# A reordered first stage, GpSimd sums of key features, and masks by bank

## The chip, the cores and the metric

The kernel runs on one core of a Trainium2 chip. The metric is the device time of one execution in microseconds. The times shown come from three runs; one more execution was taken with the profiler.

## The reference

The input x has 16 batches of 256 tokens with 128 features, f32. Both branches read the same normalised input.

```
xn  = (x - mean) / sqrt(var + 1e-5)
q, k = elu(xn @ Wq.T) + 1, elu(xn @ Wk.T) + 1        # 16 heads of 8
v   = xn @ Wv.T
kv, k_sum = sum over tokens of k*v and k, per batch and head
att = (q . kv) / (q . k_sum + 1e-6) @ Wo.T
e   = argmax(xn @ centroids.T)                       # one of 8 experts per token
alpha = sigmoid(affinity of e)
y   = xn' + relu(LN_e(xn') @ w1[e].T + b1[e]) @ w2[e].T + b2[e]   # xn' is the token's row
out = x + att + alpha * y + (1 - alpha) * xn'
```

The feature map elu(a) + 1 equals relu(a) + exp(-relu(-a)), a sum of two terms. The kernel computes these two terms apart.

## The kernel before

The 4096 tokens are 32 tiles of 128 tokens, two tiles to a batch. Each engine has its own instruction list in the order of the code, and semaphores tie the lists together; nothing is planned at run time apart from the expert and the tile of each step, which engines read from `word`. The program has these stages.

**First stage** (lines 258 to 270, 410 to 425, 512 to 520, 740 to 752). x is loaded in pieces: four tiles, four tiles, then the chunks of 12 and 12 (`CHUNK` = 0, 8, 20, 32). SP issues the loads of the affinity and value weights between them. For each chunk DVE takes the statistics of every tile (`statistics`), the variance (`moments`), waits for ACT's square root (`sqrt_of`), and refines the reciprocal root (`rsqrts`). Each of these short steps needs the result of the one before, so `step` puts one instruction of other work, the generator `filling`, between them. While the first chunk's moments run, the filling is the statistics of the second chunk, which wait for its load. The tiles are then normalised in groups of four: three by ACT, one by DVE (`XN_ACT` = 3). PE transposes a group (`transpose_x`), ACT copies it to `xnT`, PE multiplies it with the value and centroid weights (`values`), and ACT copies that to `v_all` (`copy_v`).

**Choice and positions** (lines 854 to 864). DVE chooses the expert of each token, 24 tiles and then 8 (`CHOOSE`), PE counts ranks, and DVE turns them into positions, into comparisons of tile (`hot_tiles`) and lane (`hot_lanes`), all in bf16. PE's 32 token products (`tokens`, line 536) invert the order, and DVE writes the indices (`slot_tokens`) and the words of the steps (`words`).

**Early keys** (lines 575 to 582). Meanwhile PE projects keys and ACT makes the two terms of the features of batches 0 to 5 (`K_EARLY`): relu into `feat_k`, exp into `k_exp`. PE multiplies each term with the values, two products for each tile and term, f32 (`keys_values_early`, line 560), summed in PSUM; three batches share a bank. The token products stand in PE's list behind batch 4.

**Late keys** (lines 584 to 588, 883 to 890). For batches 6 to 15 DVE adds the terms (`features_k`) and PE multiplies once. Two banks take turns, so each product of batch b waits until DVE has masked batch b - 2 (`mask_kv`). GpSimd meanwhile gathers rows of the sorted tokens by indirect DMA, paced by `k_ready`. DVE ends with `owners` and the scaling of the first three gathered tiles.

**Steps** (lines 641 to 660, 951 to 967). 39 expert steps: PE turns a row tile, multiplies with w1 (line 629) and w2 (line 637); ACT applies the bias and relu; DVE applies the norm's weights and adds the result into the row. Every third step carries a part of one of 12 attention batches.

**End** (lines 661 to 670, 972 to 985). Attention batches 12 to 15 are pipelined over PE, ACT and DVE, while SP reads the scattered rows back in eight pieces (`y_back`). DVE then adds the eight pieces to x, each of which SP stores.

## Time and profile before

| what | value |
|---|---|
| three runs | 186.24, 188.2, 188.57 us; median 188.2 |
| profiled execution, its own time | 184.78 us |
| its span in the trace | 183.0 us |
| PE busy | 145.4 us (79%) |
| DVE busy | 113.0 us (62%) |
| ACT busy | 108.9 us (60%) |
| GpSimd busy | 68.3 us (37%) |
| DMA | 26.15 MB, mean 143 GB/s |

The span runs from the first to the last instruction of the trace, and 1.8 us of the execution lie around it. Busy shares are means over stages with different limits; PE's tasks are pipelined, so a busy PE is not PE at its peak.

### The profile page before, as it was taken

Reading aid. Unit: us, or ns where it says so; the run is one execution under the profiler, and the core shown is the slowest. Engines: PE = TensorE matmul, PEld = TensorE weight load, DVE = VectorE, ACT = ScalarE, POOL = GpSimd, SP = SyncE. Lnnn points to the kernel's source line nnn. Section 1 sums busy time; section 2 is a strip of 40 time slices with the busy share of each in tenths; the row PEclk is TensorE's granted clock in tenths of the full one; section 3 lists DMA queues with packets and bytes.
Section 4 is the critical chain, followed back from the end, with each engine's and each line's share of the span. In section 5 each row is a group of like instructions: output and inputs, shape, how many; then the busy total and the mean of one; then the engine's idle time right before and its main releaser. Section 6 shows DMA issues by size and latency. Waiting matters only on the chain. (4 is left out here: it accounts for less than half of the span.)

```text
span 183.0 us, 4677 instructions
## 1 busy us (share of the span) xinstructions
PE 145.4 (79%) x1130; PEld 134.8 (74%) x1130; DVE 113.0 (62%) x422; ACT 108.9 (60%) x331; POOL 68.3 (37%) x93
## 2 busy tenths in 40 slices
PE   0026977799967389999999999999999999986710
PEld 0025967799966178988989898898988988965510
DVE  3488131995654646756767567676665756547783
ACT  8556999872453176586576756766567575446200
POOL 7500000000364227777778764343343434442000
PEclk9999999999999999999999999999999999999995
DMA  4995000091082125556554454433544334102978
GB/s 133 325 408 231 0 0 2 0 401 75 12 230 79 30 72 153 162 143 171 146 166 150 134 169 147 139 115 110 149 134 149 114 115 140 36 29 62 309 265 309
DMA packets 15145, 26.15 MB, mean 143 GB/s; under 512 B 2704, under 2 KB 7312, under 8 KB 14992
## 3 DMA queue, kind: packets, MB, share of 16 engines
q1 hardware_dynamic: 13072, 21.59, 35.8%
q0 software_dynamic: 2048, 4.26, 8.3%
q8 instruction: 10, 0.16, 0.4%
q14 instruction: 15, 0.12, 0.2%
HBM read 19.49 MB, written 6.36 MB: 141 GB/s over the span
## 5 line engine op out<-in xcount | busy, mean ns | idle before, releaser
L461 ACT ACTIVATE hT<-bank,b 128x128 f32<-128x128 f32 x156 | 44.6, 368 | 31.5 <-PE bank L629 31.5
L343 POOL DMA_INDIRECT rows<-z_rows,token_at x32 | 30.8, 962 | 60.3 <-DVE token_at L827 41.2
L351 POOL DMA_INDIRECT y_rows_out<-rows,token_at x32 | 31.3, 979 | 36.7 <-DVE rows L941 34.3
L629 PE MATMUL bank<-zT,w_now 128*128 128x128 f32 x312 | 41.7, 276 | 0.8 <-DVE zT L928 0.6
L637 PE MATMUL bank<-w,hT 128*128 x312 | 41.4, 276 | 0.6 <-ACT hT L461 0.6
L629 PEld LDWEIGHTS bank<-zT,w_now 128*128 128x128 f32 x312 | 37.9, 191 | 1.8 <-DVE zT L928 1.8
L637 PEld LDWEIGHTS bank<-w,hT 128*128 128x128 f32 x312 | 38.1, 192 | 1.0 <-issue 1.0
L928 DVE TENSOR_SCALAR zT<-xn,ln_g,ln_b 128x128 f32 x39 | 14.7, 377 | 15.9 <-issue 13.2
L499 PE MATMUL bank<-ident,xn 128*128 128x128 f32 x32 | 7.0, 363 | 14.1 <-DVE xn L731 14.1
L941 DVE SCALAR_TENSOR_TENSOR rows<-y_own,weight,rows 128x128 f32 x39 | 13.6, 349 | 5.3 <-DVE y_own L935 2.8
L499 PEld LDWEIGHTS bank<-ident,xn 128*128 128x128 f32 x32 | 5.3, 192 | 14.7 <-issue 12.8
L467 ACT ACTIVATE xn<-bank 128x128 f32<-128x128 f32 x32 | 8.7, 273 | 8.8 <-PE bank L623 6.5
L623 PE MATMUL bank<-ident,scaled 128*128 128x128 f32 x32 | 9.4, 295 | 5.7 <-DVE scaled L922 4.6
L508 PE MATMUL bank<-cent_wv,xnT 128*128 128x136 f32 x64 | 12.2, 342 | 2.1 <-ACT v_all L407 2.1
L508 PEld LDWEIGHTS bank<-cent_wv,xnT 128*128 128x128 f32 x64 | 10.8, 244 | 2.7 <-issue 2.6
L623 PEld LDWEIGHTS bank<-ident,scaled 128*128 128x128 f32 x32 | 4.5, 141 | 10.4 <-DVE scaled L922 7.4
L397 ACT ACTIVATE xn<-x,shift,rstd 128x128 f32<-128x128 f32 x24 | 10.0, 484 | 3.4 <-DVE shift L725 3.4
L436 ACT ACTIVATE k_neg<-bank 128x256 f32<-128x256 f32 x16 | 6.2, 387 | 9.3 <-PE bank L550 8.9
L896 DVE SCALAR_TENSOR_TENSOR feat_q<-bank,k_exp 128x256 f32<-128x256 f32 x16 | 6.8, 425 | 7.4 <-ACT k_exp L451 7.3
L935 DVE TENSOR_TENSOR y_own<-bank,b 128x128 f32<-128x128 f32 x39 | 11.2, 286 | 0.3 <-issue 0.3
L600 PE MATMUL bank<-kv_all,feat_q 128*128 128x144 f32 x64 | 10.6, 288 | 0.9 <-DVE feat_q L896 0.9
L616 PE MATMUL bank<-wo,headsT 128*128 128x128 f32 x64 | 10.0, 278 | 0.6 <-DVE x L916 0.6
(119 smaller groups left out, 236.1 us busy)
## 6 DMA issues: line engine op xcount, KB each, us to landing
w_now<-in_w1T SPq DMA_DIRECT2D x39, 256.0 KB
z_rows<-xn SPq DMA_DIRECT2D x4, 528.0 KB, 5.1
w<-in_w2T SPq DMA_DIRECT2D x1, 2048.0 KB, 10.3
feat_k<-y_rows_out SPq DMA_DIRECT2D x8, 256.0 KB, 5.2
out<-x SPq DMA_DIRECT2D x8, 256.0 KB, 2.4
x<-in_x SPq DMA_DIRECT2D x2, 768.0 KB, 6.0
x<-in_x SPq DMA_DIRECT2D x2, 256.0 KB, 3.0
b<-in_b SPq DMA_DIRECT2D x1, 512.0 KB, 5.9
```

Source lines behind the costliest of these rows:

```text
L343: g.indirect_dma_start(out=rows[:, t, :], out_offset=None, in_=z_dram, in_offset=bass.IndirectOffsetOnAxis(ap=token_at[:, t:t + 1], axis=0 ...
L351: g.indirect_dma_start(out=y_dram, out_offset=bass.IndirectOffsetOnAxis(ap=token_at[:, t:t + 1], axis=0), in_=rows[:, t, 0:D], in_offset=None,
L461: last = a.activation(hT[:, par, c * P:(c + 1) * P], bank[2 + par][:, c * P:(c + 1) * P], ACT.Relu, bias=b1[:, c, bass.ds(e, 1)])
L499: last = t_.transpose(bank[gr % 2][:, j * P:(j + 1) * P], xn[:, gr * TG + j, 0:D], ident[:, :])
L508: last = t_.matmul(bank[2 + b % V_BANKS][:, j * (E + D):(j + 1) * (E + D)], xnT[:, t * P:(t + 1) * P], cent_wv[:, :], start=True, stop=True)
L600: mm = t_.matmul(num_bank(b)[:, j * KVW:(j + 1) * KVW], feat_q[:, par, j * P:(j + 1) * P], kv_all[:, b, :], start=True, stop=True)
L623: t_.transpose(bank[ZT][:, 0:P], scaled[:, t % TURN, :], ident[:, :]).then_inc(turn_done, 1)
L629: last = t_.matmul(bank[2 + par][:, c * P:(c + 1) * P], w1_now[:, s % W1_RING, c * P:(c + 1) * P], zT[:, par, :], start=True, stop=True)
L637: last = t_.matmul(bank[y_bank(s)][:, 0:D], hT[:, par, c * P:(c + 1) * P], w2[:, bass.ds(e * (FC * D) + c * D, D)], start=(c == 0), stop=( ...
L928: v_.tensor_scalar(zT[:, par, :], one(rowsT, tile), ln_g[:, bass.ds(e, 1)], ln_b[:, bass.ds(e, 1)], ALU.mult, ALU.add).then_inc(zt_ready, 1)
L935: v_.tensor_tensor(y_own[:, par, :], bank[y_bank(s)][:, 0:D], b2[:, bass.ds(e * D, D)], ALU.add).then_inc(y_own_ready, 1)
L941: v_.scalar_tensor_tensor(one(rows, tile), y_own[:, par, :], weight[:, par, :], one(rows, tile), ALU.mult, ALU.add)\
```

## The change

The first stage is reordered. The filling of the first chunk's moments and root steps is empty, the statistics of chunk 1 follow DVE's normalising of chunk 0, and those of chunk 2 fill chunk 1. ACT loads the table of the square root by a small activation ahead of its long copy, and takes three, two or one of four tiles, by chunk. The x loads are issued ahead of the weights. The choice of experts is made in 16, 12 and 4 tiles. GpSimd adds the two feature terms of batches 0 to 5, and PE multiplies the sum once. All key-value products go three batches to a bank, and DVE masks a bank at a time; the last two masks go into the first step. `owners` and the scaling of the first three tiles move into the key features, the first two turns and the first query projection into PE's key loop. At the end the rows are read back in four pieces, and DVE adds them between the last attention batches.

```diff
-    XN_ACT = 3
-    CHOOSE = (0, 24, 32)
+    XN_ACT = (3, 2, 1)
+    CHOOSE = (0, 16, 28, 32)
-        RANKS, TOKENS, KV_EARLY, KV_LATE = 7, 4, 5, (7, 4)
+        RANKS, TOKENS, KV = 7, 4, (5, 6, 7, 4, 5, 6)
@@ sync: first loads, and the rows read back
                 load_x(X_FIRST if c == 0 else CHUNK[c], CHUNK[c + 1]).then_inc(x_in[c], 16)
-                if c == 0:
-                    sp.dma_start(cent_wv[:, 0:E], cent_dram).then_inc(cent_wv_in, 16)
-                    sp.dma_start(cent_wv[:, E:E + D], wv_dram).then_inc(cent_wv_in, 16)
+            sp.dma_start(cent_wv[:, 0:E], cent_dram).then_inc(cent_wv_in, 16)
+            sp.dma_start(cent_wv[:, E:E + D], wv_dram).then_inc(cent_wv_in, 16)
...
-            for c in range(PIECES):
-                part = slice(c * TP, (c + 1) * TP)
+            for c in range(PIECES // 2):
+                part = slice(2 * c * TP, 2 * (c + 1) * TP)
                 sp.dma_start(y_back[:, part, :], y_t[:, part, :]).then_inc(y_in[c], 16)
@@ gpsimd, ahead of the gathers
+            for b in range(K_EARLY):
+                pool.wait_ge(k_exp_ready, b + 1)
+                two = feat_k[:, TB * b:TB * (b + 1), :].rearrange("p j d -> p (j d)")
+                g.tensor_tensor(two, two, k_exp[:, b % K_BANKS, :], ALU.add).then_inc(k_summed, 1)
@@ scalar, first stage
+            act.wait_ge(rows_ready, 1)
+            a.activation(warm[:, :], lane_row[:, 0:1], ACT.Sqrt)
             expand_lanes()
             sqrt_of(0)
             normalise(0)
             normalise(1)
-            for gr in range(NG + LAG):
+            copy_xnT(0)
+            copy_xnT(1)
+            sqrt_of(1)
+            copy_v(0)
+            copy_v(1)
+            normalise(2)
+            normalise(3)
+            for gr in range(2, NG + LAG):
                 if gr < NG:
                     copy_xnT(gr)
-                if (gr + 2) * TG in CHUNK[:-1]:
-                    sqrt_of(CHUNK.index((gr + 2) * TG))
-                    if (gr + 2) * TG == CHUNK[-2]:
-                        a.activation(warm[:, :], mean[:, 0:1], ACT.Exp, scale=0.0)
+                if gr == 3:
+                    sqrt_of(2)
+                    a.activation(warm[:, :], mean[:, 0:1], ACT.Exp, scale=0.0)
...
-                wait_for(act, kv_early, min(b - K_BANKS + 1, K_EARLY))
+                wait_for(act, k_summed, min(b - K_BANKS + 1, K_EARLY))
@@ tensor, keys
             def keys_values_early(b):
-                pe.wait_ge(k_exp_ready, b + 1)
-                wait_for(pe, v_copied, b + 1)
+                pe.wait_ge(k_summed, b + 1)
                 at = b % KV_PER_BANK * KVW
                 for j in range(TB):
-                    for part, feat in enumerate((feat_k[:, TB * b + j, :], k_exp[:, b % K_BANKS, j * P:(j + 1) * P])):
-                        last = t_.matmul(bank[KV_EARLY + b // KV_PER_BANK][:, at:at + KVW], feat, v_all[:, TB * b + j, E:E + KVW],
-                                         start=(j == 0 and part == 0), stop=(j == TB - 1 and part == 1))
+                    last = t_.matmul(bank[KV[b // KV_PER_BANK]][:, at:at + KVW], feat_k[:, TB * b + j, :], v_all[:, TB * b + j, E:E + KVW],
+                                     start=(j == 0), stop=(j == TB - 1))
...
             def keys_values(b):
                 pe.wait_ge(k_ready, b - K_EARLY + 1)
-                wait_for(pe, kv_ready, b - KV_BANKS + 1 if b >= K_EARLY + KV_BANKS else 0)
+                if b >= 12:
+                    pe.wait_ge(kv_ready, (b // KV_PER_BANK - 3) * KV_PER_BANK)
...
             def turn_rows(t):
                 pe.wait_ge(scaled_ready, t + 1)
+                pe.wait_ge(k_ready, NB - K_EARLY)
...
+            pe.wait_ge(index_ready, 1)
+            for i in range(K_EARLY + K_BANKS - 1, NB + KV_LAG):
+                if i < NB:
+                    project_k(i)
+                if i - KV_LAG >= K_EARLY:
+                    keys_values(i - KV_LAG)
+                if i >= NB + KV_LAG - 2:
+                    turn_rows(i - (NB + KV_LAG - 2))
+                if i == NB + KV_LAG - 2:
+                    project_q(0)
@@ vector, first stage
-            filling = statistics(1)
-            moments(0, filling)
-            for c in range(NCH):
-                rsqrts(c, filling)
-                finish(filling)
-                filling = normalise(c)
-                if c + 1 < NCH:
-                    moments(c + 1, filling)
-                finish(filling)
-                filling = statistics(c + 2)
+            moments(0, nothing)
+            rsqrts(0, nothing)
+            finish(normalise(0))
+            finish(statistics(1))
+            filling = statistics(2)
+            moments(1, filling)
+            rsqrts(1, filling)
+            finish(normalise(1))
+            finish(filling)
+            moments(2, nothing)
+            rsqrts(2, nothing)
+            finish(normalise(2))
@@ vector, late keys
-            for i in range(K_EARLY, NB + KV_LAG + 1):
-                if i < NB:
-                    features_k(i)
-                if i < K_EARLY + K_EARLY // KV_PER_BANK:
-                    mask_kv_early(i - K_EARLY)
-                if i - KV_LAG - 1 >= K_EARLY:
-                    mask_kv(i - KV_LAG - 1)
-            owners()
+            for b in range(K_EARLY, NB):
+                features_k(b)
+                if b == K_EARLY:
+                    mask_kv(0)
+                    mask_kv(1)
+                if b == K_EARLY + 1:
+                    owners()
+                if b == 12:
+                    mask_kv(2)
+                if b >= NB - TURN:
+                    scale(b - (NB - TURN))
+            mask_kv(3)
@@ vector, first step
+                if s == 0:
+                    mask_kv(4)
+                    mask_kv(5)
@@ vector, end
+            def add_rows(c):
+                part = slice(c * TP, (c + 1) * TP)
+                dve.wait_ge(y_in[c // 2], 16)
+                dve.wait_ge(base_ready, (c + 1) * TP // TB)
+                v_.tensor_tensor(x[:, part, :], x[:, part, :], y_back[:, part, :], ALU.add).then_inc(summed, 1)
...
                 if 0 <= b - 3 - IN_STEPS and b - 3 < NB:
                     add_attention(b - 3)
-
-            for c in range(PIECES):
-                part = slice(c * TP, (c + 1) * TP)
-                dve.wait_ge(y_in[c], 16)
-                dve.wait_ge(base_ready, (c + 1) * TP // TB)
-                v_.tensor_tensor(x[:, part, :], x[:, part, :], y_back[:, part, :], ALU.add).then_inc(summed, 1)
+                if i >= 4:
+                    add_rows(2 * i - 8)
+                    add_rows(2 * i - 7)
+            add_rows(6)
+            add_rows(7)
```

## Rows read from the trace of the kernel before

**Rows 1.** The busy windows: us, busy us of each engine, clock, DMA share, GB/s.

```profile
62.50:150.00 87.50, 83.99 (x695) 78.70 (x696) 56.62 (x216) 57.21 (x200) 46.60 (x48) 1.00 0.46 138
```

**Rows 2.** Timeline, first stage: start us, us, engine, line, operation; brackets: idle before.

```profile
2.10 3.62 ACT L402 ACTIVATE lane_neg<-lane_row 128x4096 bf16<-128x4096 bf16 x1
2.79 1.02 SPq L256 DMA_DIRECT2D x<-in_x  x2
8.05 0.29 DVE L683 BATCH_NORM_STATS2 stats<-x 128x6 f32<-128x128 f32 x1 [2.31 <-DMA x<-in_x]
10.80 0.15 DVE L725 SCALAR_TENSOR_TENSOR shift<-mean,rstd 128x8 f32<-128x8 f32 x1
15.85 0.15 DVE L725 SCALAR_TENSOR_TENSOR shift<-mean,rstd 128x12 f32<-128x12 f32 x1
```

**Rows 3.** Timeline of ACT, one group of four tiles, and the last value copies.

```profile
25.77 0.58 ACT L388 ACTIVATE xnT<-bank 128x512 f32<-128x512 f32 x1
26.25 1.26 ACT L397 ACTIVATE xn<-x,shift,rstd 128x128 f32<-128x128 f32 x3
27.40 0.66 ACT L407 ACTIVATE v_all<-bank 128x272 f32<-128x272 f32 x2
27.96 0.60 ACT L388 ACTIVATE xnT<-bank 128x512 f32<-128x512 f32 x1
31.80 1.78 ACT L407 ACTIVATE v_all<-bank 128x272 f32<-128x272 f32 x4
```

**Rows 4.** Timeline from the choice of experts to the token products.

```profile
34.85 0.42 ACT L440 ACTIVATE k_exp<-k_neg 128x256 f32<-128x256 f32 x1
35.09 0.23 DVE L784 TENSOR_TENSOR chosen<-rank_e,first 128x64 bf16<-128x64 f32 x1
36.37 0.41 PE L560 MATMUL bank<-v_all,k_exp 128*128 128x144 f32 x2
36.61 0.41 PE L560 MATMUL bank<-v_all,feat_k 128*128 128x144 f32 x2
38.69 0.69 DVE L810 TENSOR_TENSOR tile_hot<-tile_start,hi 128x1024 bf16<-128x1024 bf16 x1
40.42 2.49 DVE L820 TENSOR_TENSOR lane_neg<-lane_neg,lo_neg 128x1024 bf16<-128x1024 bf16 x4
42.81 4.18 PE L536 MATMUL bank<-tile_val,lane_neg 128*128 128x64 bf16 x32
```

**Rows 5.** Timeline, GpSimd's first instructions and DVE's copy beside them.

```profile
1.31 0.81 DVE L741 COPY tile_start<-start_row 128x1024 bf16<-128x1024 bf16 x1 [1.31 <-POOL start_row L305]
1.51 0.75 POOL L308 MEMSET before<- 128x128 bf16 x1
2.42 0.29 POOL L310 TENSOR_SCALAR_AFFINE_SELECT ident<-ident 128x128 f32<-128x128 f32 x1 [0.16 <-POOL before L308]
4.62 0.21 POOL L327 MEMSET ones<- 128x128 bf16 x1
```

**Rows 6.** Timeline from the end of the tokens to the first expert product.

```profile
46.81 0.63 PE L550 MATMUL bank<-wk,xnT 128*128 128x128 f32 x4
48.13 0.40 DVE L868 SCALAR_TENSOR_TENSOR feat_k<-bank,k_exp 128x256 f32<-128x256 f32 x1
48.46 0.58 DVE L875 TENSOR_TENSOR kv_all<-bank,head_mask 128x432 f32<-128x432 f32 x1
60.35 0.19 DVE L848 SCALAR_TENSOR_TENSOR row_pos<-ex_f,step_pos 128x39 f32<-128x39 f32 x1
64.30 1.13 PE L629 MATMUL bank<-zT,w_now 128*128 128x128 f32 x8
```

**Rows 7.** Last step and end: timeline, then windows of 1 us.

```profile
162.72 1.15 PE L637 MATMUL bank<-w,hT 128*128 x8 [0.56 <-ACT hT L461]
175.03 4.90 DVE L985 TENSOR_TENSOR x<-x,feat_k 128x512 f32<-128x512 f32 x8
175.00:176.00 1.00, 0.00 (x0) 0.00 (x0) 1.00 (x3) 0.00 (x0) 0.00 (x0) 1.00 0.31 119
```

More of the change, by code:

```diff
@@ L168, in linear_attention_and_routed_experts @@
         gather_in = [sem(f"gather_in{i}") for i in range(AHEAD)]
-        y_in = [sem(f"y_in{c}") for c in range(PIECES)]
+        y_in = [sem(f"y_in{c}") for c in range(PIECES // 2)]
         summed = sem("summed")
@@ L199, in linear_attention_and_routed_experts, with chunk_of @@
         block = ctx.enter_context(nc.Block())
+        def chunk_of(t):
+            return [t < end for end in CHUNK[1:]].index(True)
         def wait_for(eng, s, n):
@@ L388, in copy_xnT @@
                 a.activation(xnT[:, gr * TG * P:(gr + 1) * TG * P], bank[gr % 2][:, :], ACT.Copy).then_inc(xnT_ready, 1)
-            def chunk_of(t):
-                return [t < end for end in CHUNK[1:]].index(True)
             def normalise(gr):
                 act.wait_ge(rstd_ready, chunk_of(gr * TG) + 1)
-                for t in range(gr * TG, gr * TG + XN_ACT):
+                for t in range(gr * TG, gr * TG + XN_ACT[chunk_of(gr * TG)]):
                     last = a.activation(xn[:, t, 0:D], x[:, t, :], ACT.Identity, bias=shift[:, t:t + 1], scale=rstd[:, 0, t:t + 1])
@@ L582, in _ @@
                     tokens()
-            pe.wait_ge(index_ready, 1)
-            for i in range(K_EARLY + K_BANKS - 1, NB + KV_LAG):
-                if i < NB:
-                    project_k(i)
-                if i - KV_LAG >= K_EARLY:
-                    keys_values(i - KV_LAG)
             def project_q(b):
@@ L643, in _ @@
             steps = Steps(pe)
-            turn_rows(0)
-            turn_rows(1)
             for s in range(NSTEP + 1):
-                if (b := batch(s, 0)) is not None:
+                if (b := batch(s, 0)):
                     project_q(b)
@@ L890, in _, with mask_kv @@
-            owners()
+            def mask_kv(g):
+                some = slice(g * KV_PER_BANK, min((g + 1) * KV_PER_BANK, NB))
+                n = some.stop - some.start
+                if some.stop <= K_EARLY:
+                    dve.wait_ge(kv_early, some.stop)
+                else:
+                    dve.wait_ge(kv_done, some.stop - K_EARLY)
+                v_.tensor_tensor(kv_all[:, some, :], bank[KV[g]][:, 0:n * KVW].rearrange("p (b c) -> p b c", c=KVW),
+                                 head_mask[:, :].unsqueeze(1).to_broadcast([P, n, KVW]), ALU.mult).then_inc(kv_ready, n)
@@ L946, in _ @@
             dve.wait_ge(own_ready, 2)
-            for t in range(TURN):
-                scale(t)
             steps = Steps(dve)
```

33 lines of the change are left out of this document (12 added, 21 removed).

## The prediction

> **What bounds the kernel now.** The busy windows come first. From 62.5 to 150 us the expert steps keep PE at 96% busy [rows 1], and the change only takes one query projection out of their first one. So they are a block of fixed length, and what decides is when the block starts (first expert product at 64.30) and what comes after it. Ahead of it I read the timeline engine by engine, looking at the idle time in brackets. Four places matter. (a) DVE sits 2.31 us waiting for x in the middle of the statistics of the first chunk, because a statistic of the second chunk stands in its queue [rows 2]. (b) From 18 to 31 us ACT is the pace: a group of four tiles costs it a copy, three normalised tiles and two value copies, and the copies of xnT start 2.19 us apart (25.77, 27.96) [rows 3]. (c) From the choice of experts (35.3) to the token sum (42.8) two chains race: DVE's, whose last link is the lane comparison that starts at 40.42, and PE's, which has five batches of keys ahead of the token products. The token products could use the first quarter of the lanes at about 41.05 and begin at 42.81, so PE ends last there by 1.76 us [rows 4]. (d) From 46.81 to 64.30, 17.5 us, keys go round PE, ACT and DVE, and then owners and scaling follow [rows 6]. At the end DVE adds the expert rows in 4.90 us after everything else, and the DMA engines are only 31% busy while it starts [rows 7].
>
> **Part 1, first stage.** Without the interleaved statistics the first chunk's moments run on from 5.6: about 1 us to the variance (6.6), 0.25 for the root, 1.3 for the Newton step: scales at 8.1 where they came at 10.95 [rows 2]. The root needs its table and the end of ACT's lane copy; the warming load takes the place of the one at the start, so the lane copy ends near 5.95, ahead of 6.6: no cost. SP now issues both x chunks some 1 us earlier (the first of them went out at 2.79 [rows 2], behind two small loads) and the value weights last; 64 KB behind 2 MB of x should land near 9, and the first value product comes near 11.8, so that costs nothing (cover gone: each us of lateness is one). Groups 0 and 1 then take ACT to 12.3. DVE does the 12 statistics after its own tiles (8.7 + 2.5), moments 1.35, root 0.25, Newton 1.6 as before: scales of chunk 1 at 14.5 against 16.0. Transposes of group 2 start near 15.4 (before 18.1), the copy of group 3 near 19.6 (21.9), then the root and the exp table load, copy of group 4 near 23.1 (25.77). For the last three groups ACT normalises one tile instead of three; a tile is 0.4 of the 2.19, so ACT needs 1.4 and PE about 1.5 [rows 3]: the last value copy ends near 29.4, where it ended at 33.6 [rows 3]. DVE's choice of 12 tiles now has to go between the last copies, 1.6 us, plus 0.45 and 1.25 for the four last tiles: experts chosen at 31.8 against 35.32. **Gain 3.5** (2 if chunk 1 or the value weights come late, 4.5 if ACT and PE overlap better).
>
> **Part 2, early keys.** Per batch four of eight products go. A pair starts 0.24 after the pair before it, so 0.49 a batch, 2.4 us over the five batches ahead of the tokens [rows 4]. But DVE's chain allows only 1.76 of it: tokens at 5.73 after the choice instead of 7.49. In place of the products stands a GpSimd sum of two 128x256 f32 tiles. No row shows one. Nearest from below is an affine select of 128x128, one read and one write, 0.29; an iota or memset only writes. From above: a memset of 128x128 took 0.75 with DVE's bf16 copy running and 0.21 alone, a factor 3.6 [rows 5]; with 0.7 for the sum alone that is 2.5. I take **0.7** (twice the elements of the select and a second read; nearer to the undisturbed row, since most sums run beside f32 work). The Trainium skill (GPSIMD Engine Reference, Performance versus the Vector engine) gives 4497 ns for 2048 elements, by proportion an estimate of 0.56 us; the sum below would be the same. ACT gives one early batch each 0.83 (three instructions), so sums of up to 0.8 never queue. Sums 0 to 3 are over 3.3 us after the choice, before DVE's bf16 work (38.69, 3.37 after it) [rows 4]. Sum 4 falls into that bf16 work, and the token products stand behind its batch on PE. If DVE and GpSimd take turns, a sum costs the lanes its own 0.7 and waits for at most one DVE instruction. I take 1.0 for this, tokens at 6.7 after the choice. **Gain 0.8** (bounds +1.8 with no contention, -1.4 with both starving). Sum 5 has 4 us of token products to hide in. GpSimd's own queue: behind the sums stand only the gathers, which need the token index of 47.4, so the sums delay nobody there. The z stores wait for the weights of the choice and go 3.5 earlier, far ahead of the index.
>
> **Part 3, late keys and the start of the steps.** Let T be the end of the token products (before 46.8). PE: projection 8 and early batch 5, 0.95. DVE: token indices and words as before, 1.4; features 6, two masks, features 7: 0.42 each, masks 0.5 [rows 6], to T+3.1. Owners now stands here, 1.55, with features 8 to 15 queued behind it; PE waits for features 8 at T+5.1. That is the price; then three batches share a bank and no mask stands between products, so PE runs eleven pieces of 0.49 (keys 8 to 14, projections 12 to 15) to T+10.5. ACT's 0.85 a batch and DVE's 0.42 fit beneath 0.98. Turn 0, query projection 0, keys 15, turns 1 and 2: 1.9. First expert product at T+12.5 instead of T+17.5. Of the 5.0, about 1.6 is owners off the end, 1.5 the scaling and turns, the rest the mask round trips. Gathers 2 to 6 are paced by the features and come before their scaling. Masks of groups 4 and 5, 0.9, now stand ahead of query features 0, which wait for ACT at that time anyway: nothing; uncovered they cost 0.9 once. **Gain 5.0** (3 to 5.5). The steps: 0.
>
> **Part 4, the end.** DVE's row sums, 0.6 each, go between the last attention adds: two pairs before the last add, which then comes 0.7 later, two pairs after: end near 178.2 against 179.9. The DMA engines, which the stores fill from 177 on, can give back only the slack of the two us before, 1.4 at 31% busy [rows 7]. Four reads of 512 KB instead of eight of 256: the first pieces land later, near 171.5, still before 172.5 where DVE asks. **Gain 1.5** (0.5 to 2.2).
>
> **Sum.** 3.5 + 0.8 + 5.0 + 1.5 = 10.8. Against the profiled execution's own 184.8 that is 174.0; the median of the runs shown, 188.2, is 3.4 higher, and I carry that over: **177.4**.
>
> **Rivals.** *Forecast as above*, 0.55, own range 175.5 to 179.
> *The sums starve* (0.18). DVE's bf16 instructions from tile comparison to lanes run back to back for 4.2 us [rows 4], and if GpSimd gets nothing until they end, as the memset in [rows 5] waited, sum 4 is ready 8.3 after the choice, batch 4 on PE at 8.85: tokens 3.1 late, 2.1 worse than taken: **179.5**. Against it: the small gaps between instructions may do. The Trainium skill (GPSIMD Engine Reference, Key points) says that GpSimd's memory ports contend with DVE instructions in a two-port mode or with two inputs from SBUF; by that rule this is the case to expect, and the memset agrees with it.
> *The first stage gives little* (0.12): chunk 1 gains only 1.5 at its scales, and if that, not ACT's lighter groups, carries to the end, part 1 is worth 1.5: **179.4**.
> *The late keys keep their round trips* (0.08): owners and the waits on all ten features hold PE, part 3 worth 2: **180.4**.
> *The last stage and contention are better than taken* (0.04): **175**.
> *Slower* (0.02): GpSimd's sum is several times dearer. From 1 us a sum, five of them end after DVE's lanes, and each 0.1 more moves the tokens by 0.5. With sums of p us the tokens start 5p + 0.6 after the choice instead of 6.7: at 3.5 all 10.8 and a little more are gone (188.8), at 4.2 it is **192.3**, the point from which it counts as slower. It speaks against this that even the disturbed memset gives 2.5.
> *The matmuls saved are hidden anyway* (0.01): the halved products give only what DVE allows; this is already in part 2. If nothing else works either: 188.
>
> **Range and chances.** Lowest bounds of the gains add up to 5, highest to 14; taking both ends of single parts but not all at once: 173.5 to 181.5. What this measurement can tell from no change is 2%, 3.8 us: faster is below 184.4. Two weak parts at once still lie below it. Faster 0.94, within 0.04, slower 0.02.
>
> **What would show it.** Step 1: DVE's scale of chunk 0 near 8.1, last value copy near 29.4. Step 2: the GpSimd sums at 0.7, their length beside the lane comparison, and what released the first token product (lanes: forecast; keys: starving). Step 3: first expert product 12.5 after the end of the tokens, PE idle once before keys 8. The steps themselves, from the first expert product at 64.30 to the last that starts at 162.72 [rows 7], still 98.4 us; if they lengthen, the gain is given back there and the forecast is wrong. Step 4: row sums ending near 1.7 earlier relative to the last step, and no 31% window.

## The result and the profile after

The changed kernel needs 173.01 us (median of 10 runs, 172.23 to 174.43) where the kernel before needs 186.82 in 10 runs of its own (185.85 to 188.57). The ratio is 0.926, 95% interval 0.922 to 0.930: 13.8 us faster. The forecast was 177.4 with a range of 173.5 to 181.5, so the time lies 0.5 below the range. Executions of one kernel fall into a faster and a slower state, and the ratios here compare those in the faster one. The profiled execution needed 172.27 against 184.78, 12.5 less, and its span 170.5 against 183.0, also 12.5 less.

First the page of the profile of the changed kernel: the granted clock of TensorE in 40 slices, in tenths of full speed, and the group of the new GpSimd sums.

```profile
PEclk9999699997899999999999999999999999999995
...
L361 POOL TENSOR_TENSOR feat_k<-feat_k,k_exp 128x256 f32<-128x256 f32 x6 | 5.0, 825 | 23.8 <-ACT k_exp L451 23.3
```

The mean of 825 ns mixes five sums of 0.73 to 0.80 us with a last one of 1.24.

Then its timeline (start us, us, engine, line, operation), with the marks that the sum used. They answer to [rows 2], [rows 3], [rows 4], [rows 6] and [rows 7].

```profile
8.26 0.17 DVE L738 SCALAR_TENSOR_TENSOR shift<-mean,rstd 128x8 f32<-128x8 f32 x1
14.43 0.15 DVE L738 SCALAR_TENSOR_TENSOR shift<-mean,rstd 128x12 f32<-128x12 f32 x1
15.59 0.63 PE L510 MATMUL bank<-ident,xn 128*128 128x128 f32 x4 [1.95 <-DVE xn L744]
16.06 1.48 PE L519 MATMUL bank<-cent_wv,xnT 128*128 128x136 f32 x8
17.33 1.06 PE L510 MATMUL bank<-ident,xn 128*128 128x128 f32 x4
18.18 2.01 PE L519 MATMUL bank<-cent_wv,xnT 128*128 128x136 f32 x8
18.43 0.60 ACT L395 ACTIVATE xnT<-bank 128x512 f32<-128x512 f32 x1 [0.24 <-PE bank L510]
21.53 0.60 ACT L395 ACTIVATE xnT<-bank 128x512 f32<-128x512 f32 x1
...
29.67 0.19 DVE L800 TENSOR_TENSOR chosen<-rank_e,first 128x32 bf16<-128x32 f32 x1
36.42 2.48 DVE L836 TENSOR_TENSOR lane_neg<-lane_neg,lo_neg 128x1024 bf16<-128x1024 bf16 x4
37.24 4.16 PE L547 MATMUL bank<-tile_val,lane_neg 128*128 128x64 bf16 x32 [1.83 <-DVE lane_neg L836]
...
53.67 1.12 PE L634 MATMUL bank<-zT,w_now 128*128 128x128 f32 x8
...
152.00 1.15 PE L642 MATMUL bank<-w,hT 128*128 x8 [0.57 <-ACT hT L472]
```

| stretch | before | after | gain | forecast |
|---|---|---|---|---|
| start to the choice of experts (end of its last row) | 35.32 | 29.86 | 5.5 | 3.5 |
| choice to the first token product | 7.49 | 7.38 | 0.1 | 0.8 |
| token products, to the key projection behind them | 4.00 | 3.98 | 0 | 0 |
| from there to the first expert product | 17.49 | 12.45 | 5.0 | 5.0 |
| steps, first w1 to last w2 product | 98.42 | 98.33 | 0.1 | 0 |
| last w2 product to the end of the span | 20.28 | 18.50 | 1.8 | 1.5 |

Two stretches came as worked out, almost to the tenth. One gave 2.0 more than its term and 1.0 more than its upper bound, and the GpSimd sums gave nearly nothing. The stretches give 1.7 more than was forecast. The other 2.7 of the miss are not in the trace; they come from the difference between the median and the profiled time.

### The profile page after: what moved, and what is told of

Same layout as the page of the kernel before. It is cut to its first block and busy times, and to the rows that moved or that the text cites. A ratio compares the mean times of both kernels' runs of the same rounds, so it can differ in the third digit from the quotient of the medians.

```text
span 170.5 us, 4623 instructions
## 1 busy us (share of the span) xinstructions
PE 141.3 (83%) x1106; PEld 131.8 (77%) x1106; DVE 118.0 (69%) x430; ACT 104.5 (61%) x322; POOL 72.9 (43%) x99
## 5 line engine op out<-in xcount | busy, mean ns | idle before, releaser
L960 DVE SCALAR_TENSOR_TENSOR rows<-y_own,weight,rows 128x128 f32 x39 | 13.6, 349 | 5.7 <-issue 3.2
L510 PE MATMUL bank<-ident,xn 128*128 128x128 f32 x32 | 6.3, 331 | 11.9 <-ACT xn L401 9.9
L361 POOL TENSOR_TENSOR feat_k<-feat_k,k_exp 128x256 f32<-128x256 f32 x6 | 5.0, 825 | 23.8 <-ACT k_exp L451 23.3
L510 PEld LDWEIGHTS bank<-ident,xn 128*128 128x128 f32 x32 | 4.8, 175 | 12.4 <-issue 10.3
L519 PE MATMUL bank<-cent_wv,xnT 128*128 128x136 f32 x64 | 10.9, 324 | 0.4 <-ACT v_all L411 0.4
L519 PEld LDWEIGHTS bank<-cent_wv,xnT 128*128 128x128 f32 x64 | 10.0, 228 | 0.6 <-issue 0.6
L561 PE MATMUL bank<-wk,xnT 128*128 128x128 f32 x64 | 10.3, 293 | 0.0
```

The lines of the kernel that those rows point to most:

```text
L510: last = t_.transpose(bank[gr % 2][:, j * P:(j + 1) * P], xn[:, gr * TG + j, 0:D], ident[:, :])
L519: last = t_.matmul(bank[2 + b % V_BANKS][:, j * (E + D):(j + 1) * (E + D)], xnT[:, t * P:(t + 1) * P], cent_wv[:, :], start=True, stop=True)
L561: last = t_.matmul(bank[b % K_BANKS][:, j * P:(j + 1) * P], xnT[:, t * P:(t + 1) * P], wk[:, :], start=True, stop=True)
L960: v_.scalar_tensor_tensor(one(rows, tile), y_own[:, par, :], weight[:, par, :], one(rows, tile), ALU.mult, ALU.add)\
```

## The experiments

Each kernel was timed against the kernel before on the same chip. A difference of 1 us between two of them is at the edge of what the ratios can tell, so the stretches of each profile are read beside them. The ratios of e5_pe_late, e6_filling_back, e7_sums_at_end and e8_three_sums_owners, timed together, have intervals more than twice as wide as the changed kernel's, and all but that of e7_sums_at_end overlap it: for these the profile decides, and it is one execution of each. The last four columns are stretches of the table above: start to the choice, choice to the first token product, end of the token products to the first expert product, last w2 product to the end. The changed kernel is there twice (changed, e9_after_again) and differs from itself by 0.3 in the choice and 0.5 in the end, so differences of that size say nothing.

| kernel | time, us | ratio to before (95%) | span | choice | to tokens | late keys | end |
|---|---|---|---|---|---|---|---|
| changed | 173.01 | 0.926 (0.922 to 0.930) | 170.5 | 29.86 | 7.38 | 12.45 | 18.50 |
| e1_two_products | 173.72 | 0.932 (0.928 to 0.937) | 171.1 | 29.82 | 7.50 | 12.74 | 18.57 |
| e2_first_stage_only | 181.52 | 0.974 (0.968 to 0.980) | 179.7 | 29.81 | 7.50 | 19.54 | 20.28 |
| e3_act_three_tiles | 176.27 | 0.946 (0.941 to 0.950) | 173.9 | 32.84 | 7.39 | 12.69 | 18.67 |
| e4_three_sums | 171.14 | 0.920 (0.914 to 0.925) | 169.4 | 29.53 | 6.37 | 12.38 | 18.78 |
| e5_pe_late | 174.10 | 0.934 (0.920 to 0.948) | 173.0 | 31.93 | 7.38 | 12.43 | 18.94 |
| e6_filling_back | 174.99 | 0.941 (0.928 to 0.953) | 174.5 | 33.61 | 7.40 | 12.57 | 18.61 |
| e7_sums_at_end | 175.76 | 0.945 (0.932 to 0.957) | 174.0 | 30.62 | 7.39 | 13.28 | 20.36 |
| e8_three_sums_owners | 171.22 | 0.923 (0.911 to 0.934) | 168.3 | 29.54 | 6.37 | 11.49 | 18.61 |
| e9_after_again | 172.38 | 0.927 (0.922 to 0.932) | 170.9 | 29.54 | 7.39 | 12.46 | 19.01 |
| e10_best_again | 170.88 | 0.919 (0.913 to 0.924) | 168.5 | 29.54 | 6.37 | 11.49 | 18.81 |
| e11_warm_pe | 171.56 | 0.922 (0.917 to 0.927) | 168.5 | 29.51 | 6.37 | 11.51 | 18.62 |

### What the GpSimd sums are worth: e1_two_products and e4_three_sums

```diff
 # e1_two_products: range(0) and b < 0; e4_three_sums: range(3) and b < 3
-            for b in range(K_EARLY):
+            for b in range(3):
                 pool.wait_ge(k_exp_ready, b + 1)
...
-                wait_for(act, k_summed, min(b - K_BANKS + 1, K_EARLY))
+                wait_for(act, kv_early, min(b - K_BANKS + 1, K_EARLY))
...
-                pe.wait_ge(k_summed, b + 1)
+                if b < 3:
+                    pe.wait_ge(k_summed, b + 1)
+                else:
+                    pe.wait_ge(k_exp_ready, b + 1)
...
+                    parts = (feat_k[:, TB * b + j, :],) if b < 3 else (feat_k[:, TB * b + j, :], k_exp[:, b % K_BANKS, j * P:(j + 1) * P])
```

> The changed kernel with the early keys of before: no GpSimd sums, PE multiplies both terms of batches 0 to 5. Theory (the saved products are eaten): without the sums DVE's small steps and comparisons lose the 1.4 us by which they were stretched, so its lanes start 5.1 after the choice again, and PE becomes the last to arrive at the token products, 7.5 after the choice instead of 7.4. The time stays within 0.5 us of the changed kernel (about 173.2). Rival (the forecast's second step was right, the sums are worth 0.8 or more): tokens 8.2 after the choice or later, 174 or more.

> The changed kernel with GpSimd sums for batches 0 to 2 alone and two products per tile for 3 to 5. Theory (the sums stretch DVE): the sums end before DVE's last small steps and the bf16 comparisons, so at most one of the three stretched instructions stays; PE has 1.0 more to do ahead of the tokens, which start 6.4 to 6.7 after the choice instead of 7.4: 0.7 to 1.0 faster than the changed kernel, 172.1. Rival (PE or DVE is late for another reason): no gain, 173 or more.

Without any sum the kernel needs 173.72, and its token products start 7.50 after the choice instead of 7.38: within 0.12 of each other. The time is 0.7 above the changed kernel's 173.01 (by the ratios 1.2) where 0.5 was allowed; the rival's 174 and its 8.2 after the choice did not come. What took the place of the 1.76 that PE gave up stands in DVE's timeline. The changed kernel, GpSimd's six sums, the fifth and the sixth by themselves, and the DVE instructions beside them:

```profile
30.12 5.49 POOL L361 TENSOR_TENSOR feat_k<-feat_k,k_exp 128x256 f32<-128x256 f32 x6 [23.31 <-ACT k_exp L451]
33.52 0.73 POOL L361 TENSOR_TENSOR feat_k<-feat_k,k_exp 128x256 f32<-128x256 f32 x1
34.37 1.24 POOL L361 TENSOR_TENSOR feat_k<-feat_k,k_exp 128x256 f32<-128x256 f32 x1
32.71 0.72 DVE L818 TENSOR_SCALAR pos_up<-pos 128x32 f32<-128x32 f32 x1
33.56 0.74 DVE L820 SCALAR_TENSOR_TENSOR lo_neg<-pos_up,pos 128x32 bf16<-128x32 f32 x1
34.33 0.69 DVE L826 TENSOR_TENSOR tile_hot<-tile_start,hi 128x1024 bf16<-128x1024 bf16 x1
35.06 0.83 DVE L827 TENSOR_SCALAR tile_val<-tile_hot,part_no 128x1024 bf16<-128x1024 bf16 x1
```

The kernel with two products, DVE's same instructions:

```profile
32.67 0.18 DVE L823 TENSOR_SCALAR pos_up<-pos 128x32 f32<-128x32 f32 x1
32.98 0.18 DVE L825 SCALAR_TENSOR_TENSOR lo_neg<-pos_up,pos 128x32 bf16<-128x32 f32 x1
33.20 0.69 DVE L831 TENSOR_TENSOR tile_hot<-tile_start,hi 128x1024 bf16<-128x1024 bf16 x1
33.93 0.49 DVE L832 TENSOR_SCALAR tile_val<-tile_hot,part_no 128x1024 bf16<-128x1024 bf16 x1
```

The step that makes `pos_up` takes 0.72 instead of 0.18, the one that makes `lo_neg` 0.74 instead of 0.18, the bf16 product with `part_no` 0.83 instead of 0.49. That is 1.44 in sum, and the lane comparison starts 6.56 after the choice instead of 5.11. The first two of the three, 1.10 of the 1.44, are small steps ahead of the bf16 comparisons. `lo_neg` starts 0.04 behind the fifth sum and ends at 34.30, just after that sum (34.25): DVE waited for the rest of it. The comparison of the tiles, with two bf16 inputs from SBUF, starts at 34.33 and takes 0.69 with and without the sums; here it is the sixth sum, begun 0.04 later, that takes 1.24 where the other five take 0.73 to 0.80. So in these rows the two engines hold each other up, and the one that began first keeps its time. Spans on POOL are rough, but all six profiles with six sums have 0.73 in the median and 1.23 to 1.24 for the longest. The sums are not starved: they start 0.85 apart, as ACT delivers the batches.

With three sums they are over before these steps begin. GpSimd's sums and PE's first token products of that kernel:

```profile
29.80 2.49 POOL L361 TENSOR_TENSOR feat_k<-feat_k,k_exp 128x256 f32<-128x256 f32 x3 [22.97 <-ACT k_exp L451]
...
35.90 1.29 PE L547 MATMUL bank<-tile_val,lane_neg 128*128 128x64 bf16 x9
```

No DVE instruction is stretched, the lanes start 5.11 after the choice again, PE arrives last, and the tokens start 6.37 after the choice: 1.0 earlier. The time is 171.14, below the expected 172.1; the span is 1.1 less than the changed kernel's, 0.3 of it from an earlier choice. The theory of the stretched steps held, its rival fell.

### What the first stage is worth: e2_first_stage_only

```diff
 # the kernel before, with XN_ACT, CHOOSE, the x loads, and ACT's and DVE's first stage of the change
-    XN_ACT = 3
-    CHOOSE = (0, 24, 32)
+    XN_ACT = (3, 2, 1)
+    CHOOSE = (0, 16, 28, 32)
...
```

> The kernel before with the first stage of the change alone (loads, square root table, order of ACT and DVE, tiles by chunk, choice in three parts). Theory (the first term was mis-sized): experts chosen near 29.9 and everything behind shifted by 5.4: 181.4 against 186.8. Rival (the forecast's 3.5, the rest comes from a stage behind): 183.3. Third: the gain shrinks behind the choice, above 184.

The choice comes at 29.81, as in the changed kernel, so the 5.5 belongs to the first stage alone. The time, 181.52 against 186.14, is 4.6 less (the ratio 0.9735 makes it 4.9). In the profiled execution only 3.3 of the 5.5 arrive: the late keys take 19.54 instead of 17.49. The granted clock stands at 0.50, that is 1.2 GHz, from about 42.0 to 45.4 and again from 59.0 to 62.4 us, and a key projection takes 1.06 in the first of these stretches instead of 0.61. Of the 2.05, 1.7 are lost by the first product that waits for DVE's mask (6.33 after the end of the tokens instead of 4.67), and 0.4 from the first turn to the first expert product. The third case, above 184, did not come.

### ACT's share: e3_act_three_tiles

```diff
-    XN_ACT = (3, 2, 1)
+    XN_ACT = (3, 3, 3)
```

> The changed kernel, but ACT normalises three of four tiles in every chunk. If ACT is the pace of the first stage, as the forecast read it, groups 5 to 7 come 2.2 apart instead of 1.42 and the choice comes 2.5 to 3.5 later: 175.5 to 176.5. If PE's rate is what made the stage faster than forecast and ACT has slack, the choice moves by less than 1 us: below 174.

The choice comes 3.0 later and the kernel needs 3.3 more. ACT's copies of xnT in the last groups of this kernel stand 2.18 apart, as in [rows 3], where the changed kernel has 1.42 (21.53, 22.95):

```profile
23.00 0.59 ACT L395 ACTIVATE xnT<-bank 128x512 f32<-128x512 f32 x1
25.18 0.60 ACT L395 ACTIVATE xnT<-bank 128x512 f32<-128x512 f32 x1
```

ACT is the pace of the last groups, as the forecast read it.

### PE's share, and the failed price: e5_pe_late

```diff
             for gr in range(NG):
                 transpose_x(gr)
+                if gr in (2, 3):
+                    for _ in range(4):
+                        t_.matmul(bank[7][:, 0:P], ident[:, :], ident[:, :], start=True, stop=True)
```

> The changed kernel with four more f32 products of 128x128 into an unused bank behind the transposes of group 2 and of group 3, about 1.0 us of PE each. The forecast priced PE's work of these groups at the slow rows (2.0 us for eight value products) where it ran at the fast ones. If that is the failed step, PE stands on the path here: the copy of group 3 comes 1.0 later, the choice of experts 1.2 to 2.0 later, and the kernel needs 174.3 to 175. If ACT alone sets the pace, the extra products hide and the choice moves by less than 0.4: 173.2.

The choice came 2.07 later, and the span is 2.5 longer; the median of its four runs, 174.10, does not tell it from the changed kernel (the interval of its ratio is 5.1 us wide). PE and then ACT in this kernel:

```profile
15.66 1.09 PE L510 MATMUL bank<-ident,xn 128*128 128x128 f32 x4 [1.73 <-DVE xn L747]
16.54 1.91 PE L527 MATMUL bank<-ident 128*128 128x128 f32 x8
19.85 0.60 PE L510 MATMUL bank<-ident,xn 128*128 128x128 f32 x4
...
20.49 0.60 ACT L395 ACTIVATE xnT<-bank 128x512 f32<-128x512 f32 x1
```

The four f32 products (eight instructions) took 1.91 in group 2, not 1.0, because PE ran slowly until 19.6 in this execution: four transposes in 1.09, where the changed kernel has 0.63. So this kernel differs from the changed one by its extra products and by PE's clock. The transposes of group 3 end 2.06 later (20.45 instead of 18.39), the copy of group 3 starts 2.06 later (20.49 instead of 18.43), and the choice comes 2.07 later: where PE arrives last, its time goes one to one into the copy of group 3 and into the choice. It does not in the other direction: in e9_after_again PE ends these transposes 0.8 earlier than in the changed kernel (17.60), but the copy starts only 0.33 earlier and the choice comes 0.32 earlier. This is where the forecast's price failed. The kernel before has these rows for PE's work ahead of the copy of group 3; the third stands later, where PE had become fast:

```profile
18.07 1.12 PE L499 MATMUL bank<-ident,xn 128*128 128x128 f32 x4 [1.57 <-DVE xn L731]
18.98 2.02 PE L508 MATMUL bank<-cent_wv,xnT 128*128 128x136 f32 x8
...
24.22 0.63 PE L508 MATMUL bank<-cent_wv,xnT 128*128 128x136 f32 x4
```

In the changed kernel the work of the first two rows takes 0.63 and 1.48. The transposes of group 3 and the value products behind them (1.06 and 2.01, at 17.33 and 18.18) are as slow as before: they lie in a stretch with a granted clock of 0.50, from 16.6 to 20.0.

The traces' records of the granted clock say why PE was slow. In the kernel before they begin at 24.1 us, with the full clock; in the changed kernel at 13.2, in e9_after_again at 14.0, in e5_pe_late at 19.6, in e6_filling_back at 21.8, in e11_warm_pe at 7.8, and in the others from 13.4 to 14.6. Transposes and value products that lie wholly ahead of the first record take as long as those in a recorded 0.50 (1.06 to 1.12 for four, 2.0 for eight), and right behind it they are fast. So PE stood at 1.2 GHz until then, and a clock of 1.00 in a window ahead of it stands for no record.

### The first chunk: e6_filling_back

```diff
                 load_x(X_FIRST if c == 0 else CHUNK[c], CHUNK[c + 1]).then_inc(x_in[c], 16)
+                if c == 0:
+                    sp.dma_start(cent_wv[:, 0:E], cent_dram).then_inc(cent_wv_in, 16)
+                    sp.dma_start(cent_wv[:, E:E + D], wv_dram).then_inc(cent_wv_in, 16)
...
-            moments(0, nothing)
-            rsqrts(0, nothing)
-            finish(normalise(0))
-            finish(statistics(1))
+            filling = statistics(1)
+            moments(0, filling)
+            rsqrts(0, filling)
+            finish(normalise(0))
+            finish(filling)
```

> The changed kernel with the statistics of chunk 1 again between the short steps of chunk 0, and the affinity and value weights loaded between the x loads as before. The scales of chunk 0 come near 10.9 instead of 8.3. Forecast's reading: the scales of chunk 1 come 1.4 later (15.9), and since ACT and PE are then busy, 1.0 to 1.5 of it reaches the choice: 174.2. Rival (the first chunk hides): under 0.4, 173.3. Other rival (all 2.5 arrives): 175.5.

The scales of chunk 0 came at 11.36 instead of the 10.9 of the expectation, since DVE waited 3.11 us for x; that is 3.1 later than in the changed kernel:

```profile
8.61 0.29 DVE L697 BATCH_NORM_STATS2 stats<-x 128x6 f32<-128x128 f32 x1 [3.11 <-DMA x<-in_x]
11.36 0.15 DVE L739 SCALAR_TENSOR_TENSOR shift<-mean,rstd 128x8 f32<-128x8 f32 x1
```

All of it arrives at the scales of chunk 1 (17.47 against 14.43), and 3.75 at the choice, more than any of the three expectations had; the 0.7 between the two is PE, which ran slowly until 21.8 in this execution and took 1.09 for the transposes of group 2, where the changed kernel took 0.63. In the kernel before, ACT took the root of chunk 1 right after the copy of group 0; now the root stands behind the copies of groups 0 and 1, so the first chunk is on the path from its first instruction on. By the span the two kernels differ by 4.0, of which 0.7 is PE's clock, and by the ratios by 2.7, with an interval 4.6 us wide; the median of 174.99 lies between the forecast's reading and the last rival. This kernel puts back two parts at once, the order of the loads and the filling, and how the 3 us divide between them was not tested.

### The end: e7_sums_at_end

```diff
-                if i >= 4:
-                    add_rows(2 * i - 8)
-                    add_rows(2 * i - 7)
-            add_rows(6)
-            add_rows(7)
+            for c in range(PIECES):
+                add_rows(c)
```

> The changed kernel, reading the rows back in four pieces, but with all eight row sums behind the last attention add. Forecast's reading: the place of the sums is what the end gained, so the stretch from the last w2 products to the end grows from 18.5 to 20.0 or more: 174.6. Rival (the four larger reads gave it, DMA bound): the stretch stays within 0.4 of 18.5.

The end takes 20.36, as before the change (20.28), so the place of the sums gives the whole 1.8, and the larger reads give nothing that stands out of the 0.5 by which the end differs between two profiles of one kernel. (The rest of this profile's longer span is 0.8 at the choice, of which 0.5 stand at the first transposes already (10.35 instead of 9.87), and 0.8 in the late keys, where the granted clock stood at 0.50 until 47.5, 5.5 us into them.) This kernel's sums and the DMA window (share, then GB/s in the last two columns) beside their start:

```profile
165.95 4.90 DVE L993 TENSOR_TENSOR x<-x,feat_k 128x512 f32<-128x512 f32 x8
...
166.00:168.00 2.00, 0.00 (x0) 0.00 (x0) 2.00 (x5) 0.00 (x0) 0.00 (x0) 0.75 0.21 75
```

The changed kernel's sums and its window:

```profile
161.74 1.28 DVE L993 TENSOR_TENSOR x<-x,feat_k 128x512 f32<-128x512 f32 x2
163.27 1.28 DVE L993 TENSOR_TENSOR x<-x,feat_k 128x512 f32<-128x512 f32 x2
164.81 2.49 DVE L993 TENSOR_TENSOR x<-x,feat_k 128x512 f32<-128x512 f32 x4
...
165.00:167.00 2.00, 0.00 (x0) 0.00 (x0) 2.00 (x4) 0.00 (x0) 0.00 (x0) 0.95 1.08 382
```

The hole of 0.21 in the DMA engines' share is gone, and the stores flow at 382 GB/s behind the reads.

### A better version: e8_three_sums_owners, e9_after_again and e10_best_again

```diff
 # with the edit of e4_three_sums
             staircase()
+            dve.wait_ge(own_ready, 1)
+            owners()
             slot_tokens()
...
                 if b == K_EARLY:
                     mask_kv(0)
                     mask_kv(1)
-                if b == K_EARLY + 1:
-                    owners()
```

> GpSimd sums for batches 0 to 2 alone, and the row owners computed in DVE's wait for the token products instead of between the key features. The features of batch 8 no longer wait 1.55 behind the owners, and PE's one idle gap of 0.45 in the late keys goes: first expert product near 11.9 after the end of the tokens instead of 12.4, 0.4 to 0.6 faster than with the three sums alone: 170.6. Rival (PE's list is otherwise full, or the owners delay the token indices by more than the gap): no gain, 171.1 or more.

> The changed kernel as it is, to stand beside the two next kernels on one chip. Ratio to before as measured, 0.92 to 0.93. If PE's rate in the first stage differs from execution to execution, this profile may show other durations for the transposes of group 2 (0.63 or 1.1 us) than the first one.

> Three GpSimd sums and the owners in the token wait, once more, with more rounds. By the profiles (168.3 against 170.5 and, with the sums alone, 169.4) it should be 1.8 to 2.2 us faster than the changed kernel: ratio to before near 0.914. If the profiles' difference is only that the records of these two executions show no fall of the granted clock, it is 0.3 to 0.5 less.

In the changed kernel the owners end at 45.86 and PE stands idle before the first products that need the features of batch 8 (the row says how long and for whom):

```profile
45.66 0.20 DVE L868 TENSOR_TENSOR own<-row_ex,ex_f 128x39 f32<-128x39 f32 x1
46.25 0.76 PE L580 MATMUL bank<-v_all,feat_k 128*128 128x144 f32 x4 [0.26 <-DVE feat_k L884]
```

In the new kernel the owners are done before the tokens are. DVE's last owner step, then PE's products of batch 8 and the first expert product:

```profile
39.70 0.20 DVE L873 TENSOR_TENSOR own<-row_ex,ex_f 128x39 f32<-128x39 f32 x1
...
44.08 0.66 PE L585 MATMUL bank<-v_all,feat_k 128*128 128x144 f32 x4
51.39 0.78 PE L639 MATMUL bank<-zT,w_now 128*128 128x128 f32 x5
```

DVE waits for the token products 0.2 after that, so nothing is delayed. The late keys take 11.49 instead of the 12.38 of e4_three_sums, 0.9 less and twice what was expected. The gap of 0.45 had been read from the weight loads of the changed kernel, where the clock had fallen ahead of it; in e4_three_sums, with no fall, PE came to this wait earlier and stood there 0.62, until 44.86, where the products of batch 8 now start at 44.08. The profile bears the expectation out, the time of four runs does not: 171.22 is the figure of its rival, and no better than the 171.14 of e4_three_sums. With five rounds each on one chip the new kernel needs 170.88 (0.919, 0.913 to 0.924) and the changed one 172.38 (0.927, 0.922 to 0.932): 1.5 us faster in the medians, less than the 1.8 to 2.2 that the profiles had promised. The intervals of the two ratios still touch, but all six runs of the one (170.12 to 171.70) lie below all six of the other (172.17 to 173.30). How much of the 1.5 is the owners cannot be said from the medians: with the three sums alone 171.14, with both 171.22 and 170.88.

### PE kept at work before its first task: e11_warm_pe

```diff
             pe.wait_ge(ident_ready, 1)
+            for _ in range(16):
+                t_.matmul(bank[7][:, 0:P], ident[:, :], ident[:, :], start=True, stop=True)
...
+                if gr == 2:
+                    for _ in range(4):
+                        t_.matmul(bank[7][:, 0:P], ident[:, :], ident[:, :], start=True, stop=True)
                 transpose_x(gr)
```

> The same with 16 f32 products of 128x128 into an unused bank before the first transposes and 4 before those of group 2, so that PE has worked before the real work arrives. If what PE did before sets its rate in groups 0 to 3, transposes take 0.6 instead of 1.1 us for four and value products 1.1 instead of 2.0 for eight from the start; the copies of groups 0 and 1 come up to 0.5 earlier, but DVE's variance of chunk 1 then stands last, so at most 0.4 us faster. If the work before does not matter, or brings a fall of the granted clock into the stage, the same or up to 1 slower.

PE, then ACT, in this kernel:

```profile
2.47 6.35 PE L505 MATMUL bank<-ident 128*128 128x128 f32 x32 [2.47 <-POOL ident L312]
9.87 0.63 PE L512 MATMUL bank<-ident,xn 128*128 128x128 f32 x4 [1.05 <-ACT xn L401]
11.50 1.17 PE L521 MATMUL bank<-cent_wv,xnT 128*128 128x136 f32 x8
...
11.69 0.60 ACT L395 ACTIVATE xnT<-bank 128x512 f32<-128x512 f32 x1 [0.33 <-PE bank L512]
12.67 0.22 ACT L391 ACTIVATE std<-var_e 128x24 f32<-128x24 f32 x1 [0.38 <-DVE var_e L735]
```

After 6.35 us of spare products the first transposes take 0.63 for four, where the kernel without them takes 2.24 for eight, and the value products 1.17 instead of 1.85. The full clock is on record from 7.8 us here, and from 13.5 in e10_best_again. The copy of group 1 comes at 11.69 instead of 12.16, but the root starts at 12.67 instead of 12.68, here after a wait for DVE's variance, and the copy of group 2 at 16.25 instead of 16.27. It gains nothing: the span is 168.5 in both, and the time 171.56 against 170.88, since 2.8 us lie around the span of its profiled execution instead of 1.8. It shows two things: PE was slow in groups 0 and 1 because it had done no work ahead of them, and in these two groups that costs nothing.

## Why the prediction was right and wrong

The time fell below the range by two steps: the difference of 3.4 between the median and the profiled time, and the size of part 1.

**Part 1 failed in its size.** It should have been 5.5, not 3.5. Up to the scales of chunk 1 and the first transposes of group 2 the working was good: 8.1, 14.5 and 15.4 forecast, 8.26, 14.43 and 15.59 in the trace (start of the rows). Then the copy of group 3 was put at 19.6 and came at 18.43, that of group 4 at 23.1 and came at 21.53. The step that failed is the stretch from the transposes of group 2 to the copy of group 3. The forecast had 4.2 for it; the kernel before has 3.8 (18.07 to 21.90), with PE at 1.2 GHz, and the changed kernel 2.8. PE's faster work makes 1.0 of this (0.63 and 1.48 instead of 1.12 and 2.02), and 0.4 the forecast had added to its own rows; with the start 0.2 later than forecast, that is the 1.2 at the copy of group 3. e6_filling_back, where PE was slow at the same place, has 3.5 there. The stretch from the copy of group 3 to that of group 4 was priced at 3.5 and took 3.1: the root and its table load are as before (0.21 and 1.28), but ACT normalises one tile between them instead of three (0.49 instead of 1.26), and the forecast took only half of that. The choice after the last value copy (27.83 to 29.86, 2.0) was priced 0.4 too long. The 6.3 from the copy of group 4 to the end of the last value copy was right, and e3_act_three_tiles confirms its cause. The upper bound of 4.5 allowed for a better overlap of ACT and PE, not for a faster PE.

Some of the 5.5 may be the luck of the two profiled executions. Up to its extra products e5_pe_late is the changed kernel, and it got the full clock only at 19.6. If PE had been as slow as in e6_filling_back, where that cost 0.7 at the choice, part 1 would by this estimate have been 4.8, still above the upper bound.

**Part 2 was right in kind and too high by 0.7.** DVE's chain did set the limit, and taking turns was the right picture: the sums were not starved, and the fifth took 0.73 like the ones before it, where 0.7 was forecast. But contention took 1.44 from DVE's steps where 1.0 was taken, and the token products started 0.82 behind the lanes' start where 0.63 was taken: 0.1 is left of the 0.8. The step that failed is where the two meet. The forecast let only DVE's bf16 work collide with the fifth sum and held the steps ahead of it free; 1.10 of the 1.44 fell on two of those steps, and the bf16 work met the sixth sum. The Trainium skill (GPSIMD Engine Reference, Key points) names DVE instructions in a two-port mode or with two SBUF inputs as those that contend. The trace agrees for `lo_neg`, which has two inputs (0.74 instead of 0.18), and for the tile comparison, which has two as well and beside which the sixth sum took 1.24 instead of 0.73; the other two stretched instructions have one tensor input, and no run shows their mode. By the proportion of the Trainium skill (GPSIMD Engine Reference, Performance versus the Vector engine) the sum was estimated at 0.56; the trace has 0.73.

**Part 3 was right, with its working.** 12.5 was forecast and 12.45 came, with PE waiting for the features of batch 8 until 5.03 after the end of the tokens (5.1 forecast), although in the profiled execution the granted clock stood at 0.50 from 40.5 to 43.9. Without a fall e4_three_sums has 12.38. The slow pieces there lay beneath DVE's words, features and owners, which the forecast had named as what PE waits for. The owners, a price of the change by the forecast, were one: e8_three_sums_owners gets 0.9 back. No run puts back the bank order of the masks or the moved scaling, so their shares of the 5.0 are argued and not measured.

**Part 4** was 1.8 instead of 1.5, and e7_sums_at_end shows that the place of the sums gives all of it.

**The difference to the median** failed more than any term. The median of three runs stood 3.4 above the profiled time, and the forecast carried that over. For the changed kernel it is 0.7, and ten runs put the kernel before at 186.82, 2.0 above its profiled time. Of the 4.4 between 177.4 and 173.01, this is 2.7 (3.4 less 0.7), and the sum of the parts is 1.7 (12.5 less 10.8). The gain by the profiles, 12.5, lies within the bounds that the forecast gave its four parts (the lower ones add up to 4.1, not 5; the upper ones to 14). But taken from 188.2 even the upper bounds together give no less than 174.2. A range that held this difference as uncertain would have reached below 173.

**The rivals.** Starving sums, a first stage that gives little, and late keys that keep their round trips are all excluded by the table of stretches. A first stage that gives more than its bound was not among them. That the saved products are hidden anyway was given 0.01 and is what happened to part 2, though not to the whole.

**Left open.** Why the full clock came at 24.1 in the kernel before and at 19.6 and 21.8 in e5_pe_late and e6_filling_back, but from 13.2 to 14.6 in the nine others that start PE's work with the first transposes, is not settled. The kernel before and e6_filling_back start this work later (12.49 and 12.95 instead of 9.87 to 10.35), but e5_pe_late starts it at 9.87. So it is not known either whether the change brought the earlier full clock. Nor do the runs say what brings the fall of the clock in one execution and not in the next of the same program.

## What to carry to other kernels

Where the old trace has an instruction with two durations, price it by the fast row as well as by the slow one, and let the range hold both. In a stage where GpSimd and DVE both touch SBUF, work given to GpSimd can be paid for by DVE, here with 1.44 us: put it where DVE has nothing on the path, and give GpSimd only as many pieces as end before DVE's critical steps. And forecast against the profiled execution's own time, holding the step from there to the median as an uncertainty of its own, 1 to 3 us here.

## What the runs showed of the hardware

The granted clock falls to 1.2 GHz for stretches of 3 to 7 us, at places that differ between executions of the same program: from 16.6 to 20.0 and from 40.5 to 43.9 in the first profile of the changed kernel, from 37.9 to 44.7 in the second (e9_after_again). A window in the first of these falls (length, busy of PE and the other engines, and third from the end the granted clock):

```profile
17.00:18.00 1.00, 1.00 (x7) 1.00 (x6) 0.90 (x8) 1.00 (x4) 0.00 (x0) 0.50 0.23 82
```

Ahead of the first fall PE had been idle from 13.6 to 15.6 and then busy without a pause; the second came in the last microsecond of the token products. In the late keys a halved clock cost nothing where DVE set the pace: 12.45 and 12.46 in the two profiles of the changed kernel, where it lasts 2.7 and 3.8 us into them, against 12.38 in e4_three_sums without it; where it lasts 5.5 us into them (e7_sums_at_end) they take 13.28. The profiles of e4_three_sums, e8_three_sums_owners, e10_best_again and e11_warm_pe show no fall until the end of the kernel, where all thirteen have 0.50 once PE has run out of work, in the changed kernel from 166.8.

GpSimd also stretches DVE in the first stage, where the change moved DVE's variance beside a memset. One of the two variance instructions and the memset, in the changed kernel:

```profile
6.17 0.67 DVE L724 TENSOR_SCALAR var_e<-ms_b 128x8 f32<-128x8 f32 x1
6.21 0.51 POOL L339 MEMSET v_all<- 128x512 f32 x1
```

The variance took 0.67 where it took 0.15 beside nothing (0.15 for chunk 1, at 12.41), which puts about 0.45 on the path of chunk 0. In e7_sums_at_end the x tiles came later and another step, the mean, stood beside the same memset. It took 0.81, where it takes 0.15 in the kernel before (at 8.26), and the variance behind it 0.17:

```profile
6.04 0.81 DVE L720 TENSOR_SCALAR mean<-ms_a 128x8 f32<-128x8 f32 x1
```

No run tried the memset elsewhere.
